# A token tower in four stages: layer mean and running maxima moved, stage borders rebuilt, eight product chunks kept on the chip

## The chip, the cores and the metric

One Trainium2 chip, one of its cores. The metric is the device time of the whole program in microseconds (us). Before the change: 1819.44 us, the median of 3 runs (1813.27 to 1820.43). The profile is one more execution of the same program.

## What is computed

16 x 1024 tokens of width 256. An embedding (gene table, an expression value through a small leaky network, positions) is layer-normalised. Then a linear attention by a running sum of rotated values, with a projection back, is added. Then a gated feed-forward follows, in which every tensor is quantised by its own largest magnitude:

```
h  = layernorm(gene_emb[ids] + expression(values) + pos) * gamma + beta
v  = layernorm(h) @ Wv.T
h1 = h + real(cumsum(v * rotors) * conj(rotors)) @ Wo.T
x  = act_qdq(layernorm(h1))          # scale = max|x| / 32767 over the WHOLE tensor
up, gate = act_qdq(x @ q(w_up).T), act_qdq(x @ q(w_gate).T)
g  = act_qdq(gate * u16(sigmoid(gate)))
o  = act_qdq(g * up)
out = h1 + o @ q(w_down).T
```

act_qdq rounds to 16 bits by a scale that is the maximum over all tokens. So the feed-forward can't be done token by token: each quantised tensor needs a pass over all 32 chunks before the next one starts.

## The kernel before, in words

The tokens are cut into 32 chunks of 512. One program runs on five engines (TensorE, VectorE, ScalarE, GpSimd and SyncE, which issues most DMAs). The order on each engine is written out by hand; engines are tied by semaphores. The stages are blocks; an engine enters the next block when all engines have left the one before:

- `prepare` (to 87 us): token rows, tables of sine and cosine, and the three feed-forward weights, quantised by blocks of 32 and cut into an upper and a lower fp16 half. A power of two of each weight's maximum is needed; GpSimd's `partition_all_reduce` finds it over the 128 partitions (L326).
- `attend`: eight pipeline steps per chunk (g, a, s, b, c, r, d, e), a different chunk in each. Chunk s gets its mean (VectorE, L674) and is centred (L683); chunk b: GpSimd adds beta to h (L480), ScalarE sums its squares (L499), VectorE inverts the root (L623); chunk c: two products and four scans (L668, L633) on VectorE; chunk r: back_re on VectorE (L716), back_im and read on GpSimd (L471, L476); chunk d: h1 and the second normalisation; chunk e: maximum of its |x2| (L662) into a running maximum (L689).
- `gate_up`: `Scales` (L736) turns the maxima of the 128 partitions into scale, inverse and products: `reduce` on GpSimd (L750), `compute` in a row of tiny VectorE operations (L763 to L769). Then per chunk: ScalarE makes 16-bit integers of x (L843), VectorE cuts them into two fp16 halves that stay on the chip (L882, L890), TensorE makes gate and up, 36 matmuls for each of the two (L782 to L784), VectorE takes maxima (L876 to L902), up goes out to DRAM.
- `gated_of_largest_gate`: factors of gate and up, and the largest gate through the sigmoid; `w.search` says whether the largest gated value has to be searched for.
- `gated_max`: if so, a pass over all chunks. In the profiled inputs it is skipped; each of TensorE, ScalarE and VectorE reads the flag (`value_load`) and branches.
- `hidden`: gate again (TensorE, 12 matmuls a unit), integers and sigmoid (ScalarE, L1105, L1109), sigmoid to 16 bits (GpSimd, L1126), gated (VectorE, L1144), up loaded and made integer (L1113), product (L1156), its maximum (L1136), product out to DRAM: 96 units.
- `down`: product chunks loaded (1.5 MB each, L1204), integers (ScalarE, L1218), fp16 halves (VectorE, L1254, L1256), 72 matmuls a chunk (L1241 to L1243), sum with h1 (L1261), out (L1222).

In `hidden` a semaphore makes GpSimd's L1126 wait until the unit before is gated.

## Time and profile before

| | |
|---|---|
| median of 3 runs | 1819.44 us |
| profiled execution | 1820.55 us, of which the span is 1818.7 |
| TensorE, VectorE, ScalarE, GpSimd busy | 83%, 77%, 56%, 29% of the span |
| prepare | 0 to 87 us |
| attend | 87 to 652 |
| gate_up | 652 to 1166 |
| the two blocks of the largest gated value | 1166 to 1176 |
| hidden | 1176 to 1531 |
| down | 1531 to 1819 |
| DMA rate in hidden and down | 245 to 324 GB/s |

The shares are means over stages with different limits. What an edit is worth is read in its own stage and, at a border, in the empty time there. Rows of a timeline show start, duration, engine, line and operation, and in square brackets how long the engine had sat idle and for whom; times are from the span's start.

### The profile page before, as it was taken

The page shows a single profiled execution, that of the slowest core. Times are in us where ns is not written, and L with a number is a line of the kernel's source. Part 1 is how long each engine was busy: PE and PEld are TensorE (multiplying, and loading weights), DVE is VectorE, ACT ScalarE, POOL GpSimd, SP SyncE. Part 2 cuts the span into 40 slices and gives each one's busy share as a digit, 9 for nine tenths or more (in the row PEclk, how much of TensorE's full clock was granted, in tenths as well). Part 3 has the DMA queues.
Part 4 walks back from the last instruction along what each step waited for, and adds up shares of the span by engine and source line. Part 5 has one row for each costly group of instructions (what it writes and reads, how often), then busy time and mean ns, then how long its engine had stood idle before and what let it go on. Part 6 is the DMA issues. An engine that isn't in the chain of part 4 may idle for free. (4 is left out here: it accounts for less than half of the span.)

```text
span 1818.7 us, 26979 instructions
## 1 busy us (share of the span) xinstructions
PE 1503.0 (83%) x8174; PEld 900.6 (50%) x8174; DVE 1408.1 (77%) x2174; ACT 1024.8 (56%) x1877; POOL 528.2 (29%) x344
## 2 busy tenths in 40 slices
PE   0178888888888659999999999687877871999998
PEld 0146666666666424444444444233333330888887
DVE  6749999999999737777777777479999996445444
ACT  1357999888988522222222222189999994233332
POOL 4048878777877400000000000022222221000000
PEclk9989999999999879999999999899999996999999
DMA  3012323322222123333333333268888886788886
GB/s 119 2 50 67 106 101 106 106 94 101 95 103 99 70 93 132 134 137 129 138 138 138 138 138 127 98 219 300 300 301 302 300 302 245 259 324 316 306 315 245
DMA packets 107217, 308.92 MB, mean 170 GB/s; under 512 B 18848, under 2 KB 36775, under 8 KB 107047
## 3 DMA queue, kind: packets, MB, share of 16 engines
q1 hardware_dynamic: 84134, 274.85, 41.8%
q0 software_dynamic: 6144, 16.79, 3.2%
q10 hardware_dynamic: 16896, 16.78, 2.7%
q8 instruction: 19, 0.31, 0.1%
q14 instruction: 24, 0.19, 0.0%
HBM read 156.48 MB, written 151.88 MB: 170 GB/s over the span
## 5 line engine op out<-in xcount | busy, mean ns | idle before, releaser
L850 ACT ACTIVATE gu_up<-gu_ps 128x1024 f32<-128x1024 f32 x96 | 98.3, 1024 | 370.7 <-PE gu_ps L784 370.7
L782 PE MATMUL gu_ps<-xhi,ffn 128*128 (+1 forms) x768 | 291.7, 380 | 15.4 <-DVE xlo L890 15.4
L783 PE MATMUL gu_ps<-xlo,ffn 128*128 (+1 forms) x768 | 291.6, 380 | 0.0
L784 PE MATMUL gu_ps<-xhi,ffn 128*128 (+1 forms) x768 | 291.6, 380 | 0.0
L1241 PE MATMUL dn_ps<-ffn,dn_hi 128*128 128x256 f16 x768 | 210.9, 275 | 45.5 <-DVE dn_lo L1256 45.3
L782 PE MATMUL hd_ps<-xhi,ffn 128*128 (+1 forms) x384 | 147.4, 384 | 80.9 <-ACT hd_gate L1105 66.6
L1242 PE MATMUL dn_ps<-ffn,dn_hi 128*128 128x256 f16 x768 | 210.7, 274 | 0.0
L1243 PE MATMUL dn_ps<-ffn,dn_lo 128*128 128x256 f16 x768 | 210.6, 274 | 0.0
L1218 ACT ACTIVATE dn_int<-dn_prod,factor 128x3072 int16<-128x3072 f32 x32 | 91.3, 2855 | 191.8 <-DMA dn_prod<-prod_scratch 95.4
L1126 POOL TENSOR_SCALAR hd_sigq<-hd_sig 128x1024 uint16<-128x1024 f32 x96 | 101.1, 1053 | 245.6 <-DVE hd_gated L1144 216.1
L572 PE MATMUL ps_out<-wo,read 128*128 128x256 f32 x512 | 123.6, 396 | 39.3 <-POOL read L476 39.3
L488 POOL DMA_INDIRECT gene<-in_gene_emb,ids x128 | 144.9, 1132 | 37.0 <-issue 30.5
L750 POOL PARTITION_ALL_REDUCE sgu_every<-largest x1 | 0.4, 370 | 506.3 <-SPq L918 506.3
L783 PE MATMUL hd_ps<-xlo,ffn 128*128 (+1 forms) x384 | 146.5, 382 | 0.0
L784 PE MATMUL hd_ps<-xhi,ffn 128*128 (+1 forms) x384 | 146.5, 382 | 0.0
L572 PEld LDWEIGHTS ps_out<-wo,read 128*128 128x128 f32 x512 | 98.0, 196 | 77.6 <-POOL read L476 34.2
L1144 DVE SCALAR_TENSOR_TENSOR hd_gated<-hd_sigq,factor,hd_gate 128x1024 int16<-128x1024 uint16 x96 | 122.2, 1273 | 16.0 <-POOL hd_sigq L1126 16.0
L471 POOL TENSOR_TENSOR back_im<-memory,sin 128x1024 f32<-128x1024 f32 x32 | 108.2, 3383 | 83.6 <-DVE memory L633 83.6
L612 PE MATMUL ps_v<-x1t,wv 128*128 128x512 f32 x256 | 118.4, 605 | 14.8 <-ACT x1t L514 14.8
L876 DVE TENSOR_REDUCE gu_unit_max<-gu_ps 128x1 f32<-128x1024 f32 x96 | 117.5, 1224 | 16.6 <-PE gu_ps L784 9.2
L895 DVE TENSOR_REDUCE gu_unit_max<-gu_up 128x1 f32<-128x1024 f32 x64 | 78.1, 1220 | 66.7 <-ACT gu_up L850 66.7
L782 PEld LDWEIGHTS gu_ps<-xhi,ffn 128*128 128x128 f16 x768 | 75.3, 98 | 106.6 <-DVE xlo L890 15.8
(171 smaller groups left out, 3346.2 us busy)
## 6 DMA issues: line engine op xcount, KB each, us to landing
up_scratch<-gu_up SPq DMA_DIRECT2D x96, 512.0 KB, 2.6
hd_up<-up_scratch SPq DMA_DIRECT2D x96, 512.0 KB, 4.0
prod_scratch<-hd_prod SPq DMA_DIRECT2D x96, 512.0 KB, 2.9
dn_prod<-prod_scratch SPq DMA_DIRECT2D x32, 1536.0 KB, 8.6
h_scratch<-h SPq DMA_DIRECT2D x32, 512.0 KB, 2.6
x2t_scratch<-x2t SPq DMA_DIRECT2D x32, 512.0 KB, 2.7
gu_xin<-x2t_scratch SPq DMA_DIRECT2D x32, 512.0 KB, 4.0
dn_res<-h_scratch SPq DMA_DIRECT2D x32, 512.0 KB, 4.1
```

Source lines behind the costliest of these rows:

```text
L471: pool.tensor_tensor(back_im[:, :, :], memory[:, r.s2, 1, :, :], w.sin[:, :, CH * r.s2:CH * (r.s2 + 1)], ALU.mult).then_inc(im_done, 1)
L488: pool.indirect_dma_start(gene[:, a.s2, i, :], None, io["gene_emb"], bass.IndirectOffsetOnAxis(ap=ids[:, a.s2, i:i + 1], axis=0))\
L572: mm = pe.matmul(ps_out[:, i * H:(i + 1) * H], read[:, r.s2, h, i * P:(i + 1) * P], w.wo[:, h, :], start=(h == 0), stop=(h == KH - 1))
L612: mm = pe.matmul(ps_v[:, o * CH:(o + 1) * CH], w.wv[:, h, o * P:(o + 1) * P], x1t[:, h, :], start=(h == 0), stop=(h == KH - 1))
L782: pe.matmul(ps[:, i * CH:(i + 1) * CH], wa, hi, start=(h == 0), stop=False)
L783: pe.matmul(ps[:, i * CH:(i + 1) * CH], wa, lo, start=False, stop=False)
L784: mm = pe.matmul(ps[:, i * CH:(i + 1) * CH], wb, hi, start=False, stop=(h == KH - 1))
L876: dve.tensor_reduce(unit_max[:, 0, u:u + 1], ps[u][:, :], AX_X, ALU.max, apply_absolute_value=True).then_inc(gate_max, 1)
L1144: dve.scalar_tensor_tensor(out=gated[:, u, :], in0=sigq[:, u, :], scalar=w.factor[:, A_INV:A_INV + 1], in1=gate[:, u, :], op0=ALU.mult, op ...
L1241: pe.matmul(dst, hi, wa, start=(k == 0), stop=False)
L1242: pe.matmul(dst, hi, wb, start=False, stop=False)
L1243: mm = pe.matmul(dst, lo, wa, start=False, stop=(k == KI - 1))
```

## The change

- The mean of the embedding (L674) is made by ScalarE, ahead of its squares, not by VectorE. Chunk maxima go into 32 columns, reduced once at the end of `attend`.
- `partition_all_reduce` is gone everywhere. `spread_columns` transposes a broadcast column on TensorE, so that each partition sees all 128 values in PSUM, and VectorE reduces them.
- Each stage's factors are computed at the end of the stage before. SyncE loads x chunks 0 and 1 into a shared buffer `w.bridge` during `attend`, and up units 0 and 1 of chunk 0 during `gate_up`.
- The two blocks between `gate_up` and `hidden` are gone: the largest gated value is computed at the end of `gate_up`; the search stands inside `hidden`, behind the first chunk's three products and the first gate and sigmoid.
- The products of the last 8 chunks stay on the chip, in the place of x halves that are used up; `down` starts with them.

```diff
+def spread_columns(pe, ps, columns, width, ident):
+    for i in range(width):
+        mm = pe.transpose(ps[:, i * P:(i + 1) * P], columns[:, i:i + 1].to_broadcast([P, P]), ident[:, :])
+    return mm
...
 # prepare
+            link(dve.tensor_reduce(wall[:, :], psW[:, :].rearrange("p (m q) -> p m q", q=P), AX_X, ALU.max))
-            pool.wait_ge(dve_step, mark["wtop"])
-            pool.partition_all_reduce(wall[:, :], wtop[:, :], P, RMAX).then_inc(wall_ready, 1)
+            pe.wait_ge(dve_step, mark["wtop"])
+            spread_columns(pe, psW, wtop, 3, w.ident).then_inc(wall_ready, 1)
...
 # attend, SyncE
+                if d and not g and d.c == NC - 4:
+                    for i in range(2):
+                        sp.wait_ge(x2_stored[i], 16)
+                        sp.dma_start(w.bridge[:, i, :], dram.x2t[i]).then_inc(w.x_in[i], 16)
 # attend, ScalarE, chunk s
                     act.wait_ge(ln_emb.total_done, TPC * (s.c + 1))
+                    wait(act, centred_done, TPC * s.c)
+                    act.activation(ln_emb.mean[:, :], ln_emb.total[:, :], ACT.Copy, scale=-1.0 / H)\
+                       .then_inc(ln_emb.mean_done, 1)
                     squared(ln_emb, s, 1, emb, ln_emb.total, H, 0)
 # attend, TensorE, at the end
+            pe.wait_ge(largest_done, 1)
+            factors.reduce(pe)
 # attend, VectorE
-                    wait(dve, largest_done, e.c)
-                    dve.tensor_reduce(chunk_max[:, :], x2t[:, e.s2, :, :].rearrange("p h t -> p (h t)"), AX_X, ALU.max,
+                    dve.tensor_reduce(chunk_max[:, bass.ds(e.c, 1)], x2t[:, e.s2, :, :].rearrange("p h t -> p (h t)"), AX_X, ALU.max,
-                if s:
-                    dve.wait_ge(ln_emb.total_done, TPC * (s.c + 1))
-                    dve.tensor_scalar(ln_emb.mean[:, :], ln_emb.total[:, :], -1.0 / H, None, ALU.mult)\
-                       .then_inc(ln_emb.mean_done, 1)
-                if e:
-                    dve.wait_ge(max_done, e.c + 1)
-                    dve.tensor_tensor(w.largest[:, 0:1], w.largest[:, 0:1], chunk_max[:, :], ALU.max)\
-                       .then_inc(largest_done, 1)
+                if e and not d:
+                    dve.wait_ge(max_done, NC)
+                    dve.tensor_reduce(w.largest[:, 0:1], chunk_max[:, :], AX_X, ALU.max).then_inc(largest_done, 1)
...
             run_steps(dve, step, OFFSETS, UNROLL, FIRST, LAST)
+            factors.compute(dve)
...
 # Scales
-    def reduce(self, pool):
-        pool.partition_all_reduce(self.every, self.largest, P, RMAX).then_inc(self.reduced, 1)
+    def reduce(self, pe):
+        spread_columns(pe, self.ps, self.largest, self.width, self.ident).then_inc(self.spread, 1)
...
+        if self.by_tensor:
+            dve.wait_ge(self.spread, 1)
+            link(dve.tensor_reduce(self.all[:, :], self.ps[:, 0:self.width * P].rearrange("p (w q) -> p w q", q=P),
+                                   AX_X, ALU.max))
...
 # gate_up, SyncE
-                if l:
+                if l and not (isinstance(l.c, int) and l.c < 2):
...
+                if m and not q:
+                    sp.wait_ge(int_done, NC)
+                    for u in range(2):
+                        sp.wait_ge(up_stored[u], 16)
+                        sp.dma_start(w.bridge[:, u, :], dram.up[0, u]).then_inc(w.up_in[u], 16)
 # gate_up, ScalarE, at the end
+            act.activation(top_sig[:, :], w.unscale[:, 0:1], ACT.Sigmoid).then_inc(top_sig_done, 1)
+            act.wait_ge(factors_done, 1)
+            act.wait_ge(top_sig_done, 1)
+            act.activation(top_gate[:, :], factors.all[:, 2:3], ACT.Copy, scale=f[:, G_INV:G_INV + 1])\
+               .then_inc(top_gate_done, 1)
+            act.wait_ge(top_gate_done, 1)
+            act.activation(top_sig[:, :], top_gate[:, :], ACT.Sigmoid, scale=f[:, G_SCALE:G_SCALE + 1])\
+               .then_inc(top_sig_done, 1)
...
+def kept(w, c, u):
+    r = c - SENT
+    at = (r // 2) * UNITS * UW + u * UW
+    return w.ints[:, r % 2, at:at + UW]
...
 # hidden, SyncE
-                    if s:
+                    if s and not (isinstance(s.c, int) and s.c >= SENT):
                         sp.wait_ge(prod_done, UNITS * s.c + u + 1)
                         sp.dma_start(dram.prod[s.c, u], prod[:, u, :]).then_inc(stored[u], 16)
 # hidden, TensorE (attempt: the search)
+            for u in range(UNITS):
+                split_products(pe, ps[u], w.ffn[0], xhi, xlo, 0, u).then_inc(mm_done, 1)
+            with search(pe):
+                run_steps(pe, attempt, *TRIES)
+                pe.wait_ge(tried_largest, UNITS * NC)
+                spread_columns(pe, ps_search, w.largest[:, 4:5], 1, w.ident).then_inc(tried_spread, 1)
+            run_steps(pe, step, OFFSETS, UNROLL, FIRST, LAST)
+            pe.wait_ge(largest_done, 1)
+            prod_factors.reduce(pe)
 # hidden, ScalarE
+            gate_and_sigmoid(Chunk(0, 0, 0, 0), 0)
+            with search(act):
+                run_steps(act, attempt, *TRIES)
+                act.wait_ge(tried_gated, UNITS * NC)
             run_steps(act, step, OFFSETS, UNROLL, FIRST, LAST)
 # hidden, VectorE
+            gated_factors.compute(dve)
             run_steps(dve, step, OFFSETS, UNROLL, FIRST, LAST)
+            prod_factors.compute(dve)
...
 # down (first 8 positions: chunks 24 to 31, from w.ints)
+            for i in range(2):
+                load(KEPT + i, i)
             run_steps(sp, step, OFFSETS, UNROLL, FIRST, LAST)
...
+                    if is_kept(q.c):
+                        src = w.ints[:, q.c % 2, (q.c // 2) * UNITS * UW:(q.c // 2 + 1) * UNITS * UW]
+                    else:
+                        act.wait_ge(prod_in[q.s2], 16 * (q.half + 1 - KEPT // 2))
+                        src = loaded(w, q.s2)
```

## Rows read from the trace of the kernel before

**Rows 1.** Busy time by stretch: us, each engine busy (count), PEclk, DMA, GB/s.
```profile
330.00:410.00 80.00, 70.59 (x367) 50.64 (x366) 77.49 (x203) 72.00 (x223) 63.49 (x37) 1.00 0.29 101
664.00:900.00 236.00, 236.00 (x1089) 106.72 (x1088) 177.99 (x193) 61.45 (x60) 0.00 (x0) 1.00 0.34 130
```

**Rows 2.** Timeline of an attention chunk: GpSimd, VectorE, ScalarE; last, a group by form.
```profile
406.31 3.40 POOL L471 TENSOR_TENSOR back_im<-memory,sin 128x1024 f32<-128x1024 f32 x1 [1.89 <-DVE memory L633]
...
412.15 2.37 POOL L480 TENSOR_TENSOR h<-h,beta 128x1024 f32<-128x1024 f32 x1
...
422.09 3.40 POOL L471 TENSOR_TENSOR back_im<-memory,sin 128x1024 f32<-128x1024 f32 x1 [1.76 <-DVE memory L633]
...
413.64 0.91 DVE L674 TENSOR_SCALAR ln_emb_mean<-ln_emb_total 128x4 f32<-128x4 f32 x1
...
416.99 0.18 DVE L623 RECIPROCAL ln_attn_inv<-ln_attn_sd 128x4 f32<-128x4 f32 x1 [0.44 <-ACT ln_attn_sd L503]
...
414.55 0.51 ACT L499 ACTIVATE squares<-h,ln_attn_mean 128x256 bf16<-128x256 f32 x1 [0.47 <-POOL h L480]
...
430.32 0.51 ACT L499 ACTIVATE squares<-h,ln_attn_mean 128x256 bf16<-128x256 f32 x1 [0.33 <-POOL h L480]
...
L503 ACT ACTIVATE ln_emb_sd<-ln_emb_square,eps 128x4 f32<-128x4 f32 x32 | 9.5, 297 | 1.0
```

**Rows 3.** Timeline of an early attention chunk, GpSimd and VectorE.
```profile
142.41 2.35 POOL L480 TENSOR_TENSOR h<-h,beta 128x1024 f32<-128x1024 f32 x1
...
142.52 2.52 DVE L683 SCALAR_TENSOR_TENSOR centred<-emb,ln_emb_mean,gamma 128x256 f32<-128x256 f32 x1
```

**Rows 4.** Timeline at the border between attend and gate_up.
```profile
649.98 0.16 DVE L689 TENSOR_TENSOR largest<-largest,chunk_max 128x1 f32<-128x1 f32 x1
...
659.72 0.38 POOL L750 PARTITION_ALL_REDUCE sx_every<-largest  x1 [27.07 <-issue]
...
663.37 0.61 PE L782 MATMUL gu_ps<-xhi,ffn 128*128 128x512 f16 x1 [15.38 <-DVE xlo L890]
```

**Rows 5.** Border before hidden: timeline, and queue rows (ns, first to last start).
```profile
1164.80 0.16 DVE L902 TENSOR_TENSOR largest<-largest,gu_chunk_max 128x3 f32<-128x3 f32 x1
...
L918 PEldq EVENT_SEMAPHORE  x1: 51/51/51, 1171.2 to 1171.2; - x1
...
L965 PEldq DRAIN  x1: 73/73/73, 1176.2 to 1176.2; - x1
...
L965 ACTq DRAIN  x1: 14/14/14, 1172.2 to 1172.2; - x1
...
1181.79 1.11 ACT L1105 ACTIVATE hd_gate<-hd_ps,factor 128x1024 int16<-128x1024 f32 x1 [12.20 <-PE hd_ps L784]
...
1191.78 1.04 POOL L1126 TENSOR_SCALAR hd_sigq<-hd_sig 128x1024 uint16<-128x1024 f32 x1 [14.90 <-issue]
...
1196.42 1.28 DVE L1144 SCALAR_TENSOR_TENSOR hd_gated<-hd_sigq,factor,hd_gate 128x1024 int16<-128x1024 uint16 x1 [0.94 <-POOL hd_sigq L1126]
...
1199.92 1.27 DVE L1144 SCALAR_TENSOR_TENSOR hd_gated<-hd_sigq,factor,hd_gate 128x1024 int16<-128x1024 uint16 x1
```

**Rows 6.** Timeline at the border between hidden and down.
```profile
1529.45 0.25 DVE L1160 TENSOR_REDUCE largest<-hd_unit_max 128x1 f32<-128x96 f32 x1
...
1540.52 0.38 POOL L750 PARTITION_ALL_REDUCE so_every<-largest  x1 [16.89 <-issue]
...
1547.67 0.39 PE L1241 MATMUL dn_ps<-ffn,dn_hi 128*128 128x256 f16 x1 [37.69 <-DVE dn_lo L1256]
```

**Rows 7.** Timeline of down, VectorE's results: the first, second and last of 32.
```profile
1558.64 1.28 DVE L1261 SCALAR_TENSOR_TENSOR dn_res<-dn_ps,factor,dn_res 128x1024 f32<-128x1024 f32 x1 [8.35 <-PE dn_ps L1243]
1566.50 1.28 DVE L1261 SCALAR_TENSOR_TENSOR dn_res<-dn_ps,factor,dn_res 128x1024 f32<-128x1024 f32 x1 [0.35 <-PE dn_ps L1243]
...
1814.01 1.28 DVE L1261 SCALAR_TENSOR_TENSOR dn_res<-dn_ps,factor,dn_res 128x1024 f32<-128x1024 f32 x1 [6.72 <-PE dn_ps L1243]
```

**Rows 8.** Timeline, eight fp32 transposes on TensorE after a pause.
```profile
646.02 1.97 PE L563 MATMUL bank<-ident,x 128*128 128x128 f32 x8 [5.70 <-ACT x L509]
```

More of the change, by code:

```diff
@@ L867, in _ @@
             run_steps(pe, step, OFFSETS, UNROLL, FIRST, LAST)
+            pe.wait_ge(largest_done, NC)
+            factors.reduce(pe)
         @block.vector
@@ new lines, in _ @@
+            for u in range(UNITS):
+                split_products(pe, ps[u], w.ffn[0], xhi, xlo, 0, u).then_inc(mm_done, 1)
[6 more added lines that the diff above has]
+            prod_factors.reduce(pe)
@@ new lines, in _, with attempt, gate_and_sigmoid @@
+        @block.scalar
+        def _(act):
+            def attempt(m):
+                for u in range(UNITS):
+                    act.wait_ge(tried_mm, UNITS * m.c + u + 1)
+                    wait(act, tried_gated, UNITS * m.c + u)
+                    act.activation(gate[:, 2, :], ps_search[:, :], ACT.Copy, scale=w.factor[:, G_INV:G_INV + 1])\
+                       .then_inc(tried_gate, 1)
+                    act.wait_ge(tried_gate, UNITS * m.c + u + 1)
+                    act.activation(sig[:, 2, :], gate[:, 2, :], ACT.Sigmoid, scale=w.factor[:, G_SCALE:G_SCALE + 1])\
+                       .then_inc(tried_sig, 1)
+            def gate_and_sigmoid(m, u):
+                act.wait_ge(mm_done, UNITS * m.c + u + 1)
+                wait(act, gated_done, UNITS * (m.c - 1) + u + 1)
+                act.activation(gate[:, u, :], ps[u][:, :], ACT.Copy, scale=w.factor[:, G_INV:G_INV + 1])\
+                   .then_inc(gate_done, 1)
+                act.wait_ge(gate_done, UNITS * m.c + u + 1)
+                wait(act, sigq_done, UNITS * (m.c - 1) + u + 1)
+                act.activation(sig[:, u, :], gate[:, u, :], ACT.Sigmoid,
+                               scale=w.factor[:, G_SCALE:G_SCALE + 1]).then_inc(sig_done, 1)
@@ L1153, in step @@
                         dve.wait_ge(upq_done, UNITS * m.c + u + 1)
-                        wait(dve, stored[u], 16 * m.c)
+                        if not (isinstance(m.c, int) and m.c >= SENT):
+                            wait(dve, stored[u], 16 * m.c)
                         wait(dve, unit_done, UNITS * (m.c - 1) + u + 1)
-                        dve.tensor_tensor(prod[:, u, :], gated[:, u, :], upq[:, u, :], ALU.mult)\
+                        dve.tensor_tensor(product(m.c, u), gated[:, u, :], upq[:, u, :], ALU.mult)\
                            .then_inc(prod_done, 1)
```

293 lines of the change are left out of this document (116 added, 177 removed).

## The prediction

> **What bounds the kernel now.** I read the busy table by stretches first. The kernel is four stages with a border between each, and each stage has its own limit. In the attention stage VectorE is busy 77.5 of 80 us, with ScalarE at 72.0 and GpSimd at 63.5. In the gate/up stage TensorE is busy for the whole stretch: 1089 matmuls in 236 us, 0.217 us each [rows 1]. In the gated stage one unit of work follows the other on VectorE every 3.50 us (1196.42, 1199.92), with no wait marked at the second [rows 5]. The down stage is read from its result rows: 7.86 us from one to the next at the start (1558.64, 1566.50), and (1814.01 - 1566.50)/30 = 8.25 us in the mean of the rest [rows 7].
>
> A full engine is not yet a bound, so I then read one chunk of the attention stage on three engines. GpSimd's back_im starts at 406.31 and again at 422.09, a period of 15.78 us. What releases what: back_im, then read, then h+beta, which starts at 412.15 and ends at 412.15 + 2.37 = 414.52, ScalarE's squares start at 414.55, VectorE's reciprocal behind them at 416.99 **after 0.44 us of idling**, then four scans, then back_im again [rows 2]. This ring closes in exactly one period, so it sets the pace, and VectorE's work outside it has slack. ScalarE has little: 0.47 and 0.33 us of waiting for h+beta in two chunks that follow each other [rows 2].
>
> Third, the borders. From the last running maximum at 649.98 to the first gate matmul at 663.37 nothing large runs, and GpSimd's all-reduce starts only at 659.72 [rows 4]. The second border has two empty spells: up to TensorE's first unit, and up to GpSimd's first sigq at 1191.78 [rows 5]. The third goes from 1529.45 to 1547.67 [rows 6].
>
> **The change part by part.** The sum is made against the profiled execution, 1820.55 us (span 1818.7 and 1.85 around it); the median shown is 1819.44, 1.1 lower.
>
> *Mean to ScalarE.* Removed from VectorE: 0.91 us in this chunk [rows 2]. But this four-element instruction does not cost 0.91 by itself; it starts at 413.64 and ends at 414.55, when GpSimd's h+beta ends at 414.52. It was waiting for GpSimd. What is next on VectorE in the same place? The small shift and centred. An early chunk shows centred in that very position: started at 142.52, beside an h+beta that ends at 142.41 + 2.35 = 144.76, it lasts 2.52 us, until GpSimd is done [rows 3]. So the wait moves to the next instruction and stays. Even if it did not, the reciprocal at 416.99 waits for ScalarE and the idle before it would grow. I take 0 us. Bounds: -0.91 for some 28 steady chunks, -25; and on the other side what ScalarE pays.
> The Trainium skill, in "SBUF — State Buffer", section "Who interferes with whom", says that a VectorE instruction with two SBUF inputs, or in a two-port mode, and a GpSimd instruction exclude each other for a whole instruction, in order of issue. Here both rows of rows 3 agree. By that rule the mean's removal is worth 0; by the busy table alone it would be 25.
>
> ScalarE gets one four-element Copy per chunk. The nearest row is the square root of the same shape, 0.297 us, some 0.21 from start to start [rows 2]. It stands ahead of the embedding squares, so all that follows is later by it, the attention squares included. They have 0.33 to 0.47 of slack: 0.21 fits, 0.30 just fits. Taken 0; if 0.2 to 0.3 a chunk stuck, +6 to +9. In the ramp, where VectorE waits for it at once, +0.3 in all.
>
> *Maxima.* The running maximum becomes one column per chunk: 32 tiny VectorE instructions go from where VectorE has slack, one reduction of 128x32 comes at the end. 0.
>
> *Prepare.* GpSimd's all-reduce of three columns, which ran beside the reciprocal, becomes three fp32 transposes and one reduction from PSUM. Eight such transposes after idling take 1.97 us, a small reduction 0.25 [rows 6, 8]. Three are about 0.9, of which the scale and reciprocal behind wtop hide most; the reduction of 384 elements, 0.5, is new on VectorE. +0.7 (0.3 to 1.5).
>
> *Border 1.* After 649.98: the last maximum ends 650.2; transpose 0.7 (cold; one), reduction 0.3, four tiny operations at 0.19 make 652.0; leaving the block 0.7; then quantising and the split as before, which is what is left of 663.37 - 659.72 without the all-reduce (0.38) and four tiny operations (0.8), 2.5: first matmul about 655.3 instead of 663.37 [rows 4]. The loads no longer count: chunks 0 and 1 are loaded some steps earlier by SP, behind the stores of chunk 28, two issues, two pipeline steps ahead of the end. What goes is GpSimd's late start, 659.72 minus 652. **-8.1** (-6 to -9).
>
> *Border 2.* Now: last maximum 1164.80. Three transposes 0.9 and the 384-element reduction 0.5 give 1166.5; five tiny operations 1167.5; ScalarE's Copy and Sigmoid 0.7 (its table is loaded ahead); four more tiny ones 1169.0; leaving the block 0.85. TensorE starts chunk 0 at 1169.9. Its first unit after a pause is slow: begun behind the flag read at 1176.2, done when ScalarE takes it at 1181.79, some 5.2 us [rows 5]. So gate(0) 1175.2, sigmoid ends 1177.4. ScalarE then reads the search flag and branches: 1.0 us (1171.2 to 1172.2) [rows 5]. Then upq(0), gate(1), sigmoid(1) at 1.1 each and sigq(1) at 1.04: gated(1) at 1182.9, against 1196.42 [rows 5]. But a new thing is late: TensorE. It ends three units at 1180.3, then **its** flag read costs 5.0 us (1171.2 to 1176.2) [rows 5], and the fourth unit begins at 1185.3. At 0.217 us a matmul it needs 2.6, at the low clock 5.1. With 5.1, gate(3), sigmoid(3) and sigq(3) bring gated(3) to 1193.8, where before it stood at 1196.42 + 2 x 3.50 = 1203.4. **-9.6** with the low clock, -12.1 with the full one. I take the low one, since the only pause of that length that these rows show at a border ends so. GpSimd's 7 us before the first sigq come right behind an all-reduce; with no all-reduce left I let them go. If they stay, gated(3) is 2 us later.
> From there VectorE's 3.50 us a unit continues; no VectorE instruction is added to or taken from a unit. The last eight chunks send no product: 12.6 MB less to write, all of it beside a full VectorE, 0.
>
> *Border 3.* The last reduction ends 1529.7. Transpose 0.7, reduction 0.3, five tiny ones 0.95, leaving the block 0.6 (no store is outstanding, as the last products stay on the chip): 1532.3. Before, all-reduce (0.38), five tiny ones (0.95), integers and halves took 1547.67 - 1540.52 = 7.15; integers and halves are 5.8 of it: first down matmul 1538.1, not 1547.67 [rows 6]. **-9.6** (-8 to -10).
>
> *Down.* Eight chunks need no product load. TensorE's floor is 7.86 a chunk (72 matmuls of half the columns of rows 1 make 7.8), the mean 8.25 [rows 7]; the difference is time in which the halves are late, since store, h1 load, product load and integers follow each other through SP's one queue. Kept chunks have their integers' input at hand: 8 x 0.39 = 3.1 less, and a little of the lead lasts; **-3.2**. Ends: 0 (store and h1 load decide all the same) and 30 x 0.39 = -11.7 (all at the floor).
>
> Sum: 0.3 + 0.7 - 8.1 - 9.6 - 9.6 - 3.2 = -29.5; 1820.55 - 29.5 = 1791.0, and against the median about 1790.
>
> **The rivals.**
> (a) *VectorE is the bound of the attention stage after all.* For: 77.5 of 80 us. Against: the 0.44 us of idling and the ring [rows 2]. It gives -25 more: 1765.
> (b) *ScalarE takes the ring over.* For: slack of only 0.33. Then 29 chunks pay about 0.3: 1799.
> (c) *Down runs at TensorE's floor throughout.* For: less is queued when its loads begin. Against: 24 chunks still move 2.5 MB each, in the same order. 8 less: 1782.
> (d) *The empty borders are not GpSimd's, but every engine's on entering a block.* Then the new chain waits as long, and only the dropped block of border 2 (about 5) and down's 3.2 are won: 1812. Against: at the second border ScalarE is through a new block's flag read 1.0 us after the block begins [rows 5], so an engine can start at once.
> (e) *The other side: VectorE gets ahead of h+beta.* Freed from the mean, VectorE could reach centred before GpSimd begins h+beta, and then GpSimd would wait for each of four centred, 1.8 us inside the ring; 28 chunks are +50: 1840. It decides from the point where VectorE gains more than 1.5 us (413.64 against 412.15) [rows 2] on GpSimd; the removal gains it none, since both engines start from the scans.
> (f) *The search runs.* Were the maxima through TensorE other values, the flag could turn and 96 units of search add hundreds of us. The inputs are the same; I give it nothing beyond (e)'s share.
>
> **How the numbers follow.** Forecast 0.62 (own range 1784 to 1797: the bounds of the borders, +-4, and of prepare and ramp), (a) 0.07, (b) 0.10, (c) 0.12, (d) 0.06, (e) and (f) 0.03. From 1776 to 1801 holds the forecast, (b) and (c), 0.84. A measurement tells about 0.5%, 9.1 us, from no change: faster 0.91, same 0.06, slower 0.03.
>
> **What would show it.** Right: back_im still starts every 15.8 us; centred's first instruction or the shift now ends with h+beta; the idle before ln_attn_inv stays or grows. First matmuls near 655, gated(3) near 1192 on the old time line, down's first matmul 9 to 10 us behind the last maximum; no GpSimd work at any border. Wrong: a period of 15 us (a) or 16.1 (b); borders of 13 us and more with every engine waiting (d); an h+beta longer than 2.4 us (e). If down's last 24 results come every 7.9 us, (c).

## The result, and the profile after

The changed kernel takes **1774.85 us** (median; 1774.07 to 1777.33), against 1816.36 for the kernel before in the same series: ratio 0.9773, 95% interval 0.9752 to 0.9794. The forecast was 1790 with a range from 1776 to 1801, so the direction was right and the gain was larger than said: 41.5 us between the medians, where the forecast had 29.5. (The forecast started from 1819.44, the median of three executions of the kernel before; a fourth has moved it to 1816.36.) The profiled execution after took 1775.38 us with a span of 1773.5; the span before was 1818.7, so the two traces differ by 45.2 us. Some 3.7 of these are the choice of the executions, since the profiled one of the kernel before is 4.2 above its median; the rows below are to be read with that in mind.

The two traces, cut at the same instructions (us; a border runs from the end of the last running maximum to the first matmul, border 2 to the start of the fourth gated result):

| stage | before | after | forecast | measured |
|---|---|---|---|---|
| prepare, to row_parts' memset | 87.0 | 77.7 | +0.7 | **-9.3** |
| attend, to its last maximum | 563.1 | 562.2 | +0.3 | -0.9 |
| border 1 | 13.2 | 4.9 | -8.1 | -8.3 |
| gate/up | 501.6 | 502.2 | 0 | +0.6 |
| border 2 | 38.5 | 24.3 | -9.6 | **-14.2** |
| gated stage | 326.3 | 326.2 | 0 | -0.1 |
| border 3 | 18.0 | 8.0 | -9.6 | -9.9 |
| down, first matmul to last result | 266.3 | 263.3 | -3.2 | -3.0 |

Two rows miss, and they make 14.6 of the 15.7 us. The experiments show that two of the rows that agree, border 3 and down, agree for partly wrong reasons.

**Prepare.** First the kernel before, in rows that the forecast had not read: GpSimd's timeline, the queue records of the iota's line (ns, first to last start), then VectorE. Columns: start, us, engine, line, operation, in brackets the idle time ahead of it.

```profile
8.00 0.98 POOL L308 IOTA pos_int<- 128x1024 int32 x1 [6.79 <-issue]
...
L308 POOLq MODIFY_POOL_CONFIG  x2: 11/11/11, 1.2 to 1.3; - x2
...
13.13 4.43 DVE L201 TENSOR_SCALAR keep<-expr 128x128 bf16<-128x128 f32 x1
...
19.54 12.14 DVE L204 TENSOR_SCALAR below<-expr 128x128 f32<-128x128 f32 x4
...
39.79 0.28 DVE L226 CAST gpart<-grow 9x256 bf16<-9x256 f32 x1
...
87.02 0.95 POOL L465 MEMSET row_parts<- 128x1024 bf16 x1 [28.64 <-POOLq L128]
```

The same places in the kernel after:

```profile
L319 POOLq MODIFY_POOL_CONFIG  x2: 20/20/20, 1.2 to 1.2; - x2
...
1.25 0.98 POOL L319 IOTA pos_int<- 128x1024 int32 x1
...
6.38 0.23 DVE L211 TENSOR_SCALAR keep<-expr 128x128 bf16<-128x128 f32 x1
...
6.90 1.01 DVE L214 TENSOR_SCALAR below<-expr 128x128 f32<-128x128 f32 x4
...
26.40 4.03 DVE L236 CAST gpart<-grow 9x256 bf16<-9x256 f32 x1
30.46 8.57 DVE L243 SCALAR_TENSOR_TENSOR angle<-turns,angle 128x2048 f32<-128x2048 f32 x3
...
77.71 0.95 POOL L484 MEMSET row_parts<- 128x1024 bf16 x1 [45.47 <-POOLq L137]
```

GpSimd no longer stands idle for 6.8 us ahead of its very first iota, for which VectorE waits. That also moves VectorE's small compares out from beside GpSimd's sums over the position table: four of them fall from 12.14 to 1.01 us. But then gpart's casts and the angles stand beside those sums in their place (a cast of 9x256 takes 4.03, where it took 0.28 in the kernel before), so of all this only 9.3 us arrive at the end of prepare.

**Attend.** The timeline of one chunk after: GpSimd, ScalarE's new mean, VectorE.

```profile
396.75 3.40 POOL L490 TENSOR_TENSOR back_im<-memory,sin 128x1024 f32<-128x1024 f32 x1 [1.83 <-DVE memory L657]
...
402.60 2.36 POOL L499 TENSOR_TENSOR h<-h,beta 128x1024 f32<-128x1024 f32 x1
...
401.66 0.19 ACT L542 ACTIVATE ln_emb_mean<-ln_emb_total 128x4 f32<-128x4 f32 x1
...
404.20 0.78 DVE L651 SCALAR_TENSOR_TENSOR ln_ffn_shift<-ln_ffn_total,ln_ffn_inv 128x4 f32<-128x4 f32 x1
...
407.43 0.18 DVE L647 RECIPROCAL ln_attn_inv<-ln_attn_sd 128x4 f32<-128x4 f32 x1 [0.74 <-ACT ln_attn_sd L522]
```

This is the forecast's picture. The mean's 0.91 us [rows 2] are gone from VectorE, but the four-element shift now lasts 0.78 us, until GpSimd's h+beta ends at 402.60 + 2.36 = 404.96, and the idle time before ln_attn_inv grew from 0.44 to 0.74. On ScalarE the Copy at 401.66 is followed by the next instruction at 401.75, so it costs 0.09 us a chunk, less than the 0.21 that it was priced at. From the first back_im to the last it is 491.3 us, 490.2 before.

**Borders.** Border 1 (TensorE, VectorE, ScalarE, TensorE):

```profile
639.97 0.48 PE L132 MATMUL bank<-ident,largest 128*128 128x128 f32 x1 [2.16 <-DVE largest L708]
640.49 0.29 DVE L783 TENSOR_REDUCE sx_every<-bank 128x1 f32<-128x128 f32 x1 [0.57 <-PE bank L132]
...
642.47 2.19 ACT L867 ACTIVATE gu_xint<-bridge,factor 128x1024 int16<-128x1024 f32 x2 [4.02 <-PEq L400]
...
644.86 0.61 PE L802 MATMUL gu_ps<-x_parts,ffn 128*128 128x512 f16 x1 [4.41 <-DVE x_parts L923]
```

Against [rows 4] GpSimd's wait is gone. The factors are ready at 641.55; from there to ScalarE's first integers at 642.47, across the change of block, are 0.92 us, for which the forecast had 0.7. Border 2, with the windows (us, busy time of each engine, granted clock of TensorE, DMA) around TensorE's first unit:

```profile
1151.52 0.59 PE L802 MATMUL hd_ps<-x_parts,ffn 128*128 128x512 f16 x1 [3.60 <-PEq L813]
...
1156.83 1.11 ACT L1068 ACTIVATE hd_gate<-hd_ps,factor 128x1024 int16<-128x1024 f32 x1 [6.68 <-PE hd_ps L804]
1157.98 1.15 ACT L1072 ACTIVATE hd_sig<-hd_gate,factor 128x1024 f32<-128x1024 int16 x1
1159.04 1.13 ACT L1082 ACTIVATE hd_upq<-bridge,factor 128x1024 int16<-128x1024 f32 x1
...
1159.34 1.05 POOL L1099 TENSOR_SCALAR hd_sigq<-hd_sig 128x1024 uint16<-128x1024 f32 x1 [536.57 <-ACT hd_sig L1072]
...
1171.31 1.27 DVE L1132 SCALAR_TENSOR_TENSOR hd_gated<-hd_sigq,factor,hd_gate 128x1024 int16<-128x1024 uint16 x1
...
1151.50:1157.40 5.90, 5.88 (x14) 2.10 (x15) 0.79 (x5) 0.57 (x1) 0.00 (x0) 0.50 0.31 93
1157.40:1162.00 4.60, 4.60 (x23) 2.06 (x22) 1.48 (x2) 4.53 (x5) 1.05 (x1) 0.99 0.18 51
```

GpSimd's sigq (1159.34) comes 0.2 us behind the end of ScalarE's sigmoid (1157.98 + 1.15 = 1159.13); in the kernel before it stood idle until 1191.78, though the sigmoid had ended at 1184.08 in that trace [rows 5]. TensorE runs its first unit at the low level (granted 0.50, that is 1.2 GHz) after 3.6 us of idling, then at the full one, and is busy for all of 4.60 us: a gap for the flag read, which the forecast put in here, is not there.

The 24.3 us of border 2 are not the same in every execution. Of the ten traces that have this border unchanged, four show 24.3 to 24.4 us and six 23.0. What differs is TensorE's clock: in the second trace of the changed kernel (the run of it beside three others, below) the granted clock is 0.50 for the first 2.5 us of the unit and 0.98 in the 3.4 us that follow, where it is 0.50 throughout in the trace above. The kernel before has 38.5 here in its own trace and 36.5 in the one with prepare's edit alone. So the gain of this border is known to about 2 us.

### The profile page after: what moved, and what is told of

The parts are those of the page before. It is cut to its first block and busy times, and to the rows that moved or that the text cites. A ratio compares the mean times of both kernels' runs of the same rounds, so it can differ in the third digit from the quotient of the medians.

```text
span 1773.5 us, 26457 instructions
## 1 busy us (share of the span) xinstructions
PE 1500.8 (85%) x8182; PEld 900.1 (51%) x8182; DVE 1395.9 (79%) x2115; ACT 1028.4 (58%) x1910; POOL 532.4 (30%) x338
## 5 line engine op out<-in xcount | busy, mean ns | idle before, releaser
L802 PE MATMUL gu_ps<-x_parts,ffn 128*128 (+1 forms) x768 | 291.9, 380 | 4.4 <-DVE x_parts L923 4.4
L803 PE MATMUL gu_ps<-x_parts,ffn 128*128 (+1 forms) x768 | 291.8, 380 | 0.0
L804 PE MATMUL gu_ps<-x_parts,ffn 128*128 (+1 forms) x768 | 291.8, 380 | 0.0
L1238 PE MATMUL dn_ps<-ffn,dn_hi 128*128 128x256 f16 x768 | 210.4, 274 | 14.6 <-DVE dn_lo L1253 14.4
L802 PE MATMUL hd_ps<-x_parts,ffn 128*128 (+1 forms) x384 | 147.6, 384 | 62.3 <-ACT hd_gate L1068 58.6
L1216 ACT ACTIVATE dn_int<-x_parts,factor 128x3072 int16<-128x3072 f32 x32 | 91.3, 2855 | 179.6 <-DVE dn_res L1258 86.9
L507 POOL DMA_INDIRECT gene<-in_gene_emb,ids x128 | 151.6, 1185 | 37.0 <-issue 30.6
L803 PE MATMUL hd_ps<-x_parts,ffn 128*128 (+1 forms) x384 | 146.8, 382 | 0.0
L804 PE MATMUL hd_ps<-x_parts,ffn 128*128 (+1 forms) x384 | 146.6, 382 | 0.0
L1251 DVE CAST dn_hi<-dn_int 128x3072 f16<-128x3072 int16 x32 | 30.7, 960 | 121.2 <-ACT dn_int L1216 121.2
L802 PEld LDWEIGHTS gu_ps<-x_parts,ffn 128*128 128x128 f16 x768 | 75.3, 98 | 95.7 <-DVE x_parts L923 4.7
```

The costliest lines, as they stand in the source:

```text
L507: pool.indirect_dma_start(gene[:, a.s2, i, :], None, io["gene_emb"], bass.IndirectOffsetOnAxis(ap=ids[:, a.s2, i:i + 1], axis=0))\
L802: pe.matmul(ps[:, i * CH:(i + 1) * CH], wa, hi, start=(h == 0), stop=False)
L803: pe.matmul(ps[:, i * CH:(i + 1) * CH], wa, lo, start=False, stop=False)
L804: mm = pe.matmul(ps[:, i * CH:(i + 1) * CH], wb, hi, start=False, stop=(h == KH - 1))
L1216: act.activation(oint[:, q.s2, :], src, ACT.Copy, scale=w.factor[:, O_INV:O_INV + 1])\
L1238: pe.matmul(dst, hi, wa, start=(k == 0), stop=False)
```

## The experiments

Eleven variants ran, and the changed kernel once more. Each time is the median of 4 executions (10 for prepare's edit alone), and each ratio is to executions of the kernel before in the same series. There were three series, in which the kernel before had medians of 1816.92, 1817.68 and 1816.56 us; across series, compare ratios. "Trace" below is one profiled execution of the kernel named.

**One all-reduce put back.** In the down stage of the changed kernel:

```diff
+        @block.gpsimd
+        def _(pool):
+            pool.partition_all_reduce(spare[:, :], w.largest[:, 5:6], P, RMAX).then_inc(spare_done, 1)
```

> The changed kernel with one all-reduce of GpSimd put back, as GpSimd's first instruction of the down stage, into a tile that nobody reads; nothing waits for it. Theory: that the program holds an all-reduce anywhere makes GpSimd start its first iota at 8.0 us instead of 1.25, and the 6.8 us become about 9 by the end of prepare, because VectorE's small compares then stand beside GpSimd's table sums. So row_parts' memset moves from 77.7 to about 87.0 and the whole kernel from 1774.9 to about 1784; the borders and the down stage stay as they are. Rival 1: what prepare gained comes from the reduction of the weights' maxima on TensorE itself, which is untouched here: iota stays at 1.25, memset at 77.7, 1775. Rival 2: the 6.8 us at the start come back, but do not add up to more by the end of prepare: 1781.7.

Measured: 1785.89 us, ratio to before 0.9838 (0.9822 to 0.9855). The start of its GpSimd timeline:

```profile
7.90 0.98 POOL L319 IOTA pos_int<- 128x1024 int32 x1 [6.68 <-issue]
...
87.38 0.95 POOL L484 MEMSET row_parts<- 128x1024 bf16 x1 [55.47 <-POOLq L137]
```

One instruction that nobody waits for, 1500 us later, costs 9.7 us at the start (memset at 87.38 instead of 77.71). The theory holds; both rivals fall. The whole is 11.0 us longer, not 9: down takes 265.5 in this trace against 263.3, and attend 563.2 against 562.2, both within what they move between executions. The Trainium skill, in "GPSIMD Engine Reference", section "2.1 Instruction dispatch", says that GpSimd's kernels are loaded at run time and that the first call after a load pays about 6 us that no instruction in the profile shows; the 6.68 and 6.79 us behind MODIFY_POOL_CONFIG agree with it in size. That they are such a load is a reading and was not tried: in the changed kernel the same record stands at 1.2 us and the iota follows at once. The forecast did not weigh the rule for prepare.

**Prepare's edit alone, in the kernel before.**

```diff
-            pool.partition_all_reduce(wall[:, :], wtop[:, :], P, RMAX).then_inc(wall_ready, 1)
+            spread_columns(pe, psW, wtop, 3, w.ident).then_inc(wall_ready, 1)
...
+            link(dve.tensor_reduce(wall[:, :], psW[:, :].rearrange("p (m q) -> p m q", q=P), AX_X, ALU.max))
```

> The kernel before with one edit alone: the weights' maxima in prepare go through TensorE's three transposes; the other all-reduces stay on GpSimd. Theory (the gain of prepare hangs on the last all-reduce leaving the program): iota still starts at about 8.0 us, and attend's row_parts memset comes within 0.3 to 1.5 us after 87.02, as the prediction had it; the whole kernel 1816 to 1818. Rival (the reduction itself was on the path): memset near 78, the whole near 1807.

Measured: 1817.56 us, ratio 1.0012 (0.9999 to 1.0025).

```profile
8.55 0.98 POOL L317 IOTA pos_int<- 128x1024 int32 x1 [7.34 <-issue]
...
88.06 0.95 POOL L474 MEMSET row_parts<- 128x1024 bf16 x1 [56.36 <-POOLq L135]
```

The edit itself costs what the forecast said (memset +1.04, of which 0.55 come from a later iota). The gain of prepare belongs to the *last* all-reduce that leaves the program, not to the one that stood in prepare.

**The mean back on VectorE**, in the changed kernel:

```diff
-                    act.activation(ln_emb.mean[:, :], ln_emb.total[:, :], ACT.Copy, scale=-1.0 / H)
...
+                if s:
+                    dve.wait_ge(ln_emb.total_done, TPC * (s.c + 1))
+                    dve.tensor_scalar(ln_emb.mean[:, :], ln_emb.total[:, :], -1.0 / H, None, ALU.mult)
```

> The changed kernel with the four means of the embedding norm back on VectorE, where they stood. Theory (the ring through GpSimd sets the pace of the attention stage, and the mean's 0.9 us was a wait for GpSimd's h+beta): back_im still starts every 15.8 us in the steady part, the time stays within 1 us of 1774.9, the mean instruction is again as long as GpSimd's h+beta lets it and the shift behind it short. Rival (VectorE is the bound): 0.9 us for each of 28 chunks, about 1800. Second rival (ScalarE was being slowed by the mean): 0.1 to 0.3 us a chunk faster, 1767 to 1772.

Measured: 1772.21 us (1771.09 to 1772.69), ratio 0.9765 (0.9749 to 0.9781); the changed kernel run again gave 0.9762 (0.9741 to 0.9783), so the two can't be told apart. Its mean instruction lasts 0.91 us again: it starts at 402.56 and ends with h+beta (401.08 + 2.37 = 403.45). The shift behind it takes 0.15, as the theory had it. Its first back_im comes at 125.5 and its last at 615.4: 489.9 us, 490.3 in that other run of the changed kernel. The move is worth nothing, and both rivals are excluded: the 25 us of VectorE as the bound, and the 0.1 to 0.3 us a chunk that ScalarE was to lose.

**The flag read first**, by TensorE ahead of chunk 0's units and by ScalarE ahead of the first gate:

```diff
-            for u in range(UNITS):
-                split_products(pe, ps[u], w.ffn[0], xhi, xlo, 0, u).then_inc(mm_done, 1)
             with search(pe):
...
+            for u in range(UNITS):
+                split_products(pe, ps[u], w.ffn[0], xhi, xlo, 0, u).then_inc(mm_done, 1)
```

> The changed kernel with the search flag read by TensorE before chunk 0's three units of products, and by ScalarE before the first gate, instead of behind them. Theory A (the prediction's price: TensorE's flag read takes 5.0 us wherever it stands; behind queued products it is only hidden by them): chunk 0's first matmul moves from 1151.52 to about 1155 to 1156.5 and all four gated results with it, +3 to +5 us, 1778 to 1780. Theory B (the flag read itself is cheap, the 5 us before were the entry into a large block): first matmul within 1 us of 1151.5, the time within 1 us of 1774.9.

Measured: 1780.06 us, ratio 0.9808 (0.979 to 0.9826). From the last maximum to the first matmul it is 1153.39 - 1143.90 = 9.5 us instead of 4.5, and to the fourth gated result 28.9 instead of 24.3. The queue records of the flag's line (ns, first start) tell what the 5.0 us are. First this kernel, then the changed one:

```profile
L1007 PEldq TENSOR_LOAD <-search x1: 487/487/487, 1148.3 to 1148.3; - x1
...
L1007 PEldq COMPARE_BRANCH  x1: 4140/4140/4140, 1149.2 to 1149.2; - x1
```
```profile
L1007 PEldq TENSOR_LOAD <-search x1: 487/487/487, 1158.3 to 1158.3; - x1
...
L1007 PEldq COMPARE_BRANCH  x1: 452/452/452, 1159.2 to 1159.2; - x1
```

The load of the flag takes 0.49 us in both. What costs is TensorE's branch behind it: 4.14 us here, 3.88 in the kernel before, 0.45 behind the queued units (0.36 to 0.46 in all ten traces that have it there). So theory A holds in its time and fails in its words: the price is the branch's, and behind products it is not only hidden but short. Why it is short there was not tried.

**TensorE for every reduction, and nothing else**, in the kernel before, in prepare and in each of the four blocks:

```diff
-            factors.reduce(pool)
+            factors.reduce(pe)
...
         dve.wait_ge(self.reduced, 1)
+        link(dve.tensor_reduce(self.all[:, :], self.ps[:, 0:self.width * P].rearrange("p (w q) -> p w q", q=P),
+                               AX_X, ALU.max))
```

> The kernel before with every all-reduce replaced by TensorE's transposes and VectorE's reduction from PSUM, and nothing else: the mean, the running maxima, the four blocks, the loads and the flag read stay where they were, and no product is kept. It tells what GpSimd's all-reduce alone cost from what the rebuilt borders bring. Theory (GpSimd changes over between all-reduce and its other work, once at the start and at each border): prepare -9.3 as in the changed kernel, border 1 13.2 -> about 7 (its loads of x are now what is late, against 4.9 with the loads ahead), border 2, last maximum to fourth gated result, 38.4 -> about 30 (24.3 rebuilt), border 3 18.0 -> about 14.4 (14.35 in the run without kept chunks); sum -27, about 1790. Rival (the borders are long because blocks are left and entered): prepare -9.3, each border within 2 us of before, about 1806.

Measured: 1793.98 us, ratio 0.9875 (0.9859 to 0.9892). The changed kernel's gain of 41.5 us falls into two parts, 22.6 us for GpSimd's all-reduces and about 19 for the rest. In prepare the memset comes at 77.36, 9.7 us earlier. At the borders both of these lines, just ahead of the first matmul of borders 1 and 3, wait for a DMA:

```profile
644.93 2.33 ACT L852 ACTIVATE gu_xint<-gu_xin,factor 128x1024 int16<-128x1024 f32 x2 [7.55 <-DMA gu_xin<-x2t_scratch]
...
1515.72 2.85 ACT L1225 ACTIVATE dn_int<-dn_prod,factor 128x3072 int16<-128x3072 f32 x1 [16.49 <-DMA dn_prod<-prod_scratch]
```

| | before | TensorE only | changed |
|---|---|---|---|
| border 1 | 13.2 | 8.5 | 4.9 |
| border 2 | 38.5 | 32.0 | 24.3 |
| border 3 | 18.0 | 13.7 | 8.0 |

The theory's 7, 30 and 14.4 were near, two of them too low, and its total of 1790 was 4 us too low; the rival, that blocks are slow to leave, falls. With GpSimd gone, the loads are next: the 9 us of GpSimd's late start lay half over a load that takes as long.

**The changed kernel again**, unchanged, beside the next three:

> The changed kernel once more, unchanged, as the measure for the three that run beside it: about 1775. It also tells how much a stage's length moves from one profiled execution to the next; in the profiles so far the down stage, first matmul to last result, took 263.3 in this kernel, 266.3 in the one before, and 262.5 in the kernel before with prepare's edit alone, though none of its code differs from the one before. If the spread of one kernel is as wide as that (about 3 us), the prediction's -3.2 for this stage is not shown by its measured -3.05.

Measured: 1775.96 us, ratio 0.9762 (0.9741 to 0.9783). Its down stage took 266.95 us, against 263.3 in the first trace. The doubt was right: the stage moves by 3.7 us between executions of one kernel. Attend took 560.5 against 562.2; the first trace has one single period of 17.1 us where this one has 15.9.

**Nothing kept.**

```diff
-KEPT = 8
+KEPT = 0
...
-        OFFSETS, UNROLL, FIRST, LAST = (0, 1, 2), 2, (KEPT + 2) // 2, NC // 2
+        OFFSETS, UNROLL, FIRST, LAST = (0, 1, 2), 2, 2, NC // 2
```

> The changed kernel with no product chunk kept on the chip: all 32 are stored and loaded again. Theory A (the prediction's): down's first eight results come 8.25 apart instead of 7.86, +3 us there, and the border before it waits for the last store and the first load, +2 to +4 us: 1780 to 1782. Theory B (what the traces now suggest): keeping eight chunks only puts off the same queueing. Right behind the kept chunks one result comes 9.7 us after its forerunner, because the load of its product stands in SP's queue behind an h1 load that waits for an output store; without kept chunks this hump is absent, down itself takes 263 +-2 as with them, and only the border is worth something: 1776 to 1779.

Measured: 1782.54 us, ratio 0.9801 (0.9784 to 0.9819), 6.6 above the changed kernel beside it. Border 3 is 14.35 us (1497.24 to 1511.59) instead of 8.04: 6.3 of the 6.6. Down took 267.7, inside the spread of the changed kernel. Neither theory had the size of the border: A 2 to 4, B less. Over all traces with the loads in SP's queue, down averages 265.5 us where nothing is kept (266.3, 262.5, 265.3, 267.7) and 265.0 where eight chunks come first (263.3, 266.95, 265.5, 263.5, 267.15, 263.3, 264.9). So the kept chunks pay at the border; a gain in the stage can't be seen in traces that move by this much. What they win at its start is given back just behind them; ScalarE and SP's queue in the first trace of the changed kernel:

```profile
1578.38 0.34 SPq L1200 DMA_DIRECT2D dn_res<-h_scratch  x1
1578.92 0.38 SPq L1191 DMA_DIRECT2D x_parts<-prod_scratch  x1
1588.91 0.33 SPq L1200 DMA_DIRECT2D dn_res<-h_scratch  x1
1590.30 0.38 SPq L1191 DMA_DIRECT2D x_parts<-prod_scratch  x1
...
1598.33 2.86 ACT L1216 ACTIVATE dn_int<-x_parts,factor 128x3072 int16<-128x3072 f32 x1 [6.99 <-DMA x_parts<-prod_scratch]
```

The product load at 1590.30 is issued only when the h1 load at 1588.91 is out, which had itself waited for an output store issued at 1579.73; ScalarE then idles 6.99 us for it, and one result comes 9.7 us after its forerunner.

**The position table late**, in prepare:

```diff
             pool.wait_ge(small_in, 16 * 9)
+            pool.wait_ge(dve_step, mark["angles"])
```

> The changed kernel with GpSimd's work on the position table in prepare (one sum, three casts, two differences of 128x2048) begun only when VectorE is through with the angles. Theory: VectorE's five small operations on gpart, 14.3 us now, are back at the 1.7 us they took in the kernel before, and the angles' 8.6 at 6.9, so wmax starts at about 28.5 instead of 42.65; GpSimd's three two-operand sums (12.7 us) then compete with the quantising of the weights and cost it 5 to 9 us there: attend's memset at 69 to 73 instead of 77.7, the time 1766 to 1771. Rival (the two engines exclude each other wherever the work stands): all 12.7 us come back, memset within 2 us of 77.7, 1773 to 1777.

Measured: 1771.31 us (1768.19 to 1776.02), ratio 0.9741 (0.9715 to 0.9767). That is 4.65 below the changed kernel beside it, but the intervals overlap, so the time alone doesn't tell the two apart. The memset comes at 73.08, at the dear end of what the theory gave, with wmax at 28.41 as expected. Its VectorE shows where the sums went:

```profile
36.84 2.36 DVE L259 TENSOR_SCALAR wpow<-wall 128x3 int32<-128x3 int32 x1
...
41.42 5.49 DVE L275 TENSOR_TENSOR wnat<-wnat,winv 128x1536 f32<-128x1536 f32 x1
46.95 2.53 DVE L276 TENSOR_SCALAR wnat<-wnat 128x1536 f32<-128x1536 f32 x1
```

A three-element operation waits 2.2 us until GpSimd's difference ends at 39.18, and the 1.76-us product takes 5.49. Of the 14.2 us that wmax gained, 4.6 remain. In this trace attend gave them back through two single long periods (17.0 and 17.1 us); in the last run below, with the same edit, it did not. Such a period is no work of this edit, since the first trace of the changed kernel has one too. What makes it was not tried.

**The h1 loads through GpSimd's queue**, in down:

```diff
-                    wait(sp, out_stored[q.s2], 16 * q.half)
-                    sp.dma_start(res[:, q.s2, :], dram.h1[source(q.c)]).then_inc(res_in[q.s2], 16)
...
+                    wait(pool, out_stored[q.s2], 16 * q.half)
+                    pool.dma_start(res[:, q.s2, :], dram.h1[source(q.c)]).then_inc(res_in[q.s2], 16)
```

> The changed kernel with the h1 loads of the down stage issued by GpSimd, which is idle there, instead of by SP, so that a product load no longer stands in SP's queue behind an h1 load that waits for an output store. Theory (the order in SP's queue makes down's 8.27 us a chunk out of TensorE's 7.86): 24 results come 7.9 apart and the hump behind the kept chunks is gone, -6 to -10 us, 1765 to 1769. Rival (the transfers themselves are the limit: 2.5 MB a chunk at the 317 GB/s that the windows show in this stage are 8.0 to 8.3 us): no change within 2 us, 1773 to 1777.

Measured: 1769.31 us, ratio 0.9726 (0.9709 to 0.9744), 6.65 less than the changed kernel beside it. The hump is gone (8.2 us at most there) and down takes 259.6 us; the last 24 results come 8.1 apart, not 7.9. So the queue's order is one cause, and the rival, that the transfers are all, falls. The DMA engines may be the other, with a share of 0.93 in this window; the spread run below tries that:

```profile
1650.00:1700.00 50.00, 48.84 (x445) 43.09 (x443) 24.45 (x19) 17.14 (x6) 3.18 (x6) 1.00 0.93 315
```

**h+beta first** in GpSimd's attention step:

```diff
+                if b:
+                    pool.wait_ge(ln_emb.out_done, TPC * (b.c + 1))
+                    pool.tensor_tensor(h0[:, b.s4, :, :], ...)
                 if r:
                     pool.wait_ge(scan_done, 4 * (r.c + 1))
...
-                if b:
```

> The changed kernel with GpSimd's order within an attention step changed: h+beta ahead of back_im and read instead of behind them. If the ring back_im, read, h+beta, ScalarE's squares, VectorE's reciprocal and scans sets the period of 15.85 us, this takes 3.4 + 2.4 us of GpSimd out of the way of the squares, and the period falls to what VectorE needs, 15.1 to 15.4: 31 periods x 0.5 to 0.7, -14 to -22 us, 1753 to 1761. If the period is VectorE's work together with its waits for the shared port, whose sum does not depend on the order, it stays within 0.1 of 15.85: 1773 to 1777.

Measured: 1958.83 us, ratio 1.0781 (1.0763 to 1.0799), an outcome that neither side had. The period is (801.0 - 128.6) / 31 = 21.7 us. GpSimd's line shows why:

```profile
417.21 2.35 POOL L489 TENSOR_TENSOR h<-h,beta 128x1024 f32<-128x1024 f32 x1 [8.50 <-ACT h L576]
419.51 2.35 POOL L495 TENSOR_TENSOR back_im<-memory,sin 128x1024 f32<-128x1024 f32 x1
```

h+beta waits for ScalarE's h, the last thing in ScalarE's step, and back_im, read and all that follows them now queue behind that wait. It shows that GpSimd's order is part of the ring; it does not show what the pace would be without h+beta in it, so the ring as the pace of 15.8 us stays a reading of the trace, which the mean's run agrees with.

**Kept chunks spread out**: unroll 8, positions 0 and 4 of each eight are kept chunks, the other six are loaded; h1 through GpSimd.

```diff
+        OFFSETS, UNROLL, FIRST, LAST = (0, 1, 2), 8, 1, NC // 8
+        def is_kept(x):
+            return x.at % 4 == 0
+        def order(x):
+            return x.at - 1 - x.at // 4
+        def source(x):
+            return SENT + 2 * x.j + x.at // 4 if is_kept(x) else 6 * x.j + order(x)
```

> The changed kernel with GpSimd issuing the h1 loads in down (1769.3 alone) and the eight kept chunks spread through the down stage, one for every three that are loaded, instead of all eight first. The bytes and the products are the same. Theory (down's last 24 chunks are limited by the transfers: 2.5 MB in each 8.1 us, DMA share 0.93, while the first eight leave the DMA engines half idle at 161 GB/s): spread out, they need 245 GB/s throughout, every result comes 7.86 to 7.9 apart, down takes 253 us instead of 259.6, and the time is about 1762 to 1764. Rival (TensorE's supply chain through ScalarE and VectorE costs the 0.25 us a chunk, not the transfers): within 1.5 us of 1769.3.

Measured: 1765.77 us (1765.11 to 1766.4), ratio 0.972 (0.9704 to 0.9736). Down takes 255.7 us, the results come 7.8 to 8.4 apart, 7.9 in the mean:

```profile
1650.00:1700.00 50.00, 49.72 (x454) 43.74 (x452) 24.01 (x18) 19.09 (x7) 3.17 (x6) 1.00 0.76 267
```

DMA share 0.76 instead of 0.93, TensorE 49.72 of 50. The direction is the theory's, the size about half of it or less: 3.5 us of 6 to 7 between the medians of two series (2.4 if each is set against the kernel before beside it, 0.9726 and 0.9720, with intervals that overlap), 4.0 in down between the traces. Down is 256.5 in the next run's trace, so the stage is shorter in both traces with spread chunks than in any other; the rival, that the spacing is TensorE's supply, is made unlikely by this and not excluded.

**Spread chunks and the late table together**: the edit above and this one.

```diff
+            pool.wait_ge(dve_step, mark["angles"])
```

> The kernel of the spread run with the position table's work in prepare begun behind the angles as well (-4.6 us up to attend's memset in the trace of that run alone). Both edits are far apart in time, so they should add: 4 to 5 us less than the spread run, about 1758 to 1760. If the attention stage gives the start back, as the trace of the late table hints (its first back_im came 4.0 us earlier, its last at the same time, through two single periods of 17.1 us), nothing is left of it: within 1.5 us of the spread run.

Measured: **1762.99 us** (1761.06 to 1764.37), ratio 0.9707 (0.9691 to 0.9723); memset at 73.61, first gate/up matmul 4.35 us earlier than in the spread run. It is 2.8 us below that run, short of the 4 to 5 expected; all its four times lie below the lowest there, though the intervals of the two ratios overlap. It beats both kernels: 0.9707 against 0.9762 in the changed one's second series, 13.0 us between the medians and 10 by ratio; the intervals do not touch.

## Why the prediction was right or wrong, point by point

- **Prepare (+0.7, measured -9.3): the step that failed.** It priced the all-reduce of the weights' maxima where it stood, beside the reciprocal. What it left out is that the program's all-reduces also delayed GpSimd's first iota, 6.8 us at time 1.2. So the cost of +0.7 was right for the edit where it stands (+1.04 measured, 0.55 of it from a later iota), and the term for the rest of the program was nothing. The same forecast saw GpSimd's idle spells at the borders come with the all-reduce and let them go; it never asked where else GpSimd stood idle on "issue". The first 10 us of the timeline show such a spell; that it goes with the last all-reduce, only the runs tell. The gain of 9.3 instead of 6.8 comes with VectorE's small operations changing places against GpSimd's sums.
- **Border 2 (-9.6, measured -14.2): three terms mis-sized.** ScalarE's flag read was set at 1.0 and cost nothing: its records lie beside the running sigmoid, and upq starts at 1159.04, when that ends. TensorE's was set at 5.0 behind the three units and left no gap. The fourth unit was set at the low clock; the granted clock is 0.99 from 1157.4 on. With all three at nothing the forecast's own steps give gated(1) at 1181.9 and gated(3) at 1188.9, 4.9 us earlier; the miss is 4.6. (In the six traces where the clock rises sooner, the border is 1.3 us shorter still. The sign that the forecast gave for this step, gated(3) near 1192, is 1.8 below its own sum.) The 5.0 us were real in the place where they were read [rows 5]; the mistake was to carry them to a place where the engine has work queued.
- **Attend (+0.3): right**, with its signs: the period kept, the wait on the shift, the idle before ln_attn_inv grown. Rival (a), 25 us, is excluded by the run with the mean put back, and (b) and (e) by the unchanged period.
- **Border 1 (-8.1, measured -8.3): right in sum, wrong in one reason.** "What goes is GpSimd's late start": GpSimd alone is 4.7. With the loads and blocks left as they were the border stays at 8.5; the other 3.6 us are what the rebuilt border saves, which the forecast had folded in by saying that the loads no longer count.
- **Border 3 (-9.6, measured -9.9): the same.** 4.2 us are GpSimd's, and 6.3 are the kept products, for which nothing need be loaded; the rebuilt border with nothing kept is 0.6 longer than the old one with TensorE's reduction (14.35 and 13.7), which makes the sum 9.9. The forecast names the kept products only as the reason that no store is outstanding, and gives them no part of the 9.6.
- **Down (-3.2, measured -3.0): agreed by chance.** The stage spreads over 3.7 us for one kernel, and traces with and without kept chunks average 0.5 apart. The 8 x 0.39 are not shown by any run. "A little of the lead lasts" was wrong: it is lost within four chunks. Rival (c), all at the floor, did not come; the last 24 are 8.27 apart.
- **Rival (d), empty borders are every engine's**, falls: replacing the all-reduce alone shortens each border by 4 to 7 us with the blocks unchanged. Rival (f): the search did not run.
- **The range** ended at 1776, 1.15 us above the median. It allowed prepare 0.3 to 1.5; a bound below nothing for a removed instruction whose engine idles elsewhere for no visible reason would have taken the result in.

## What to carry to other kernels

When the last use of a kind of instruction leaves a program, look at the whole timeline of its engine, its first microseconds too, for idle time marked as issue: here one all-reduce, 1500 us later and with nobody waiting, cost 9.7 us at the start. A wait of 9 us at a stage border may lie over a load that takes nearly as long, so removing it pays half until the load is moved too. Keep what spares transfers spread out between chunks that need them rather than in one stretch, and let no load that is due stand in a queue behind one that waits for a store.

## What the runs showed of the hardware that was not expected

- MODIFY_POOL_CONFIG stands ahead of the first iota in programs with and without an all-reduce; the iota follows after 6.7 to 7.3 us in the first kind and at once (1.25) in the second. At the borders before, the gap from it to the all-reduce was 659.72 - 652.0 = 7.7 and 1540.52 - 1531.5 = 9.0 us. Where GpSimd had done nothing else since its last all-reduce, at 1166.42, no such record stands and the all-reduce starts 1.5 us behind the maximum.
- TensorE's branch on a loaded value took 3.4 to 4.1 us with nothing queued (four traces) and 0.36 to 0.46 us behind queued matmuls (ten traces); ScalarE's and VectorE's took 0.05 and 0.06 in the same kernels.
- A VectorE operation on three elements can last 2.36 us, and a cast of 9x256 4.03, when a GpSimd operation of 4 us is under way. GpSimd can be the one that pays: its sigq at 1162.56 in the changed kernel, begun while VectorE's product of 1161.81 runs, takes 1.37 us instead of 1.05.
- The same TensorE work after the same 3.60 us of idling ran 5.9 us at the low clock in one execution of the changed kernel and 2.5 us in another; that is 1.3 us of a border of 23 to 24.
